# Routing and norm hand-overs of a four-layer gated network: bias products, address loads and half-by-half norms in another order

## The chip, the cores and the metric

The kernel runs on one core of one Trainium2 chip. A core has five engines that run their own instruction lists and meet through semaphores: TensorE (PE; weight loads are shown apart as PEld), VectorE (DVE), ScalarE (ACT), GpSimd (POOL) and SyncE (SP), which here only starts DMAs. The metric is the time of one execution on the device, in microseconds (us), less is better. "Issue" in a chain is time in which an engine waited for nothing that the profile shows; a q behind an engine's name (PEldq) is its sequencer, which reads instructions, waits, and fills registers.

## What is computed

A batch of 4 x 256 = 1024 tokens of width D = 128 goes through four layers in float32, each a cross-attention and a feed-forward part, both behind a norm and a gate:

```python
for l in range(4):
    x = x + tanh(g_xattn[l]) * xattn[l](layernorm(x), ctx)      # all four attend to the same 1024 context tokens
    x = x + tanh(g_ffn[l]) * ffn[l](layernorm(x))
# ffn[1], top-1 of 8 experts, F = 512:
expert = argmax(feats @ centroids.T); alpha = sigmoid(sum(feats * centroids[expert]))
h = norm(feats) * g[e] + b[e]; y = feats + relu(h @ W1[e].T + b1[e]) @ W2[e].T + b2[e]
out = alpha * y + (1 - alpha) * feats
# xattn[2]: softmax attention without weights; ffn[2]: a linear layer
y = x @ int4_rounded(kernel) + bias + (x @ a) @ b
# xattn[3]: perceiver attention, norms of latents and context with weights
# ffn[3], top-2 of 8 experts, F = 512, and a shared expert, FS = 256:
y = sum over the two chosen e of weight_e * ((silu(x @ gate[e]) * (x @ up[e])) @ down[e])
out = y + (silu(x @ sh_gate) * (x @ sh_up)) @ sh_down
```

## The kernel before

The 1024 tokens lie in eight tiles of 128, two halves of four tiles. Each engine has one program, in which the work of all layers is written out by hand in the order in which it is to run, with semaphore waits between engines; nothing is reordered later. `stream(n, k)` puts n products of the identity with itself on TensorE, whose results nobody reads; each is two passes in float32.

**A norm** (number n) is split in `norm_sums` (statistics and variance of one half on VectorE), a power on GpSimd (L304), `norm_tiles` (two Newton steps and the normalisation of one half's four tiles on VectorE, L278 to L284), four transposes per half on TensorE (`norm_pe`, L327) and an eviction per half on ScalarE (L338 or L340). Norm 5 stands ahead of the int4 layer: there VectorE adds the attention's second half (`last_att`, L1315), and only after both halves' sums does both halves' tiles. TensorE then does both halves' transposes, and the layer's products for all tokens (`tokens_pe`, L359). VectorE then, half by half, forms the low part of the last layer's normalised context (`context_low`, L883), adds the bias (`quantised`, L2525) and the residual, and takes the sums of norm 6. `wide_first_values_pe` (L215 to L217) needs both context_lows.

**The top-1 layer** (`f1_pe`, `f1_dve`) sorts tokens by expert. TensorE forms the logits and, with `rank_products` (L1645 to L1650), each token's rank. VectorE gets from these the position of each token (`place`, L1848), and the expert of each of 15 sorted tiles (`table`). A TensorE product (L1712) turns the positions into row numbers, which `who` copies out; GpSimd then fetches the rows of each tile with an indirect DMA (L1774). The experts' output bias, weighted (`weighted`, L1861), is a transpose (L1715), a ScalarE copy and two products (L1720). Then a loop over 15 tiles: `slot_back` transposes a fetched tile (L1681), `up` (L1686), `turn` (L1693), `output` (L1701). The weights of a tile's expert stand at an address that is only known now; `find` loads such addresses from a table in SBUF into an engine's registers, one instruction for a group of values:

```python
n = min(span, tiles - j)
for k, (at, most) in groups.items():
    _, values = nc.values_load_multi_w_load_instructions(
        tab_t[0:1, at + j:at + j + n], engines=[engine], ...)
```

**The top-2 layer** (`f3_pe`) does the same with 23 sorted tiles and two table products (L2091, from the spots L2266); two tiles of the shared expert run ahead, the others after. TensorE holds two addresses per tile: of the high part of the up weights and of the low part and the down weights. `find` loads them with `span` = 23, so in two instructions, ahead of the loop. In the loop, TensorE does for each tile one `slot_back` (L2044), `up` (L2057 to L2060), `turn` (L2068) and `output` (L2078); two tiles are under way at any time.

Of the kernel before, what the change touches and what calls it, by code (L numbers as in the profile page):

```python
# [137 lines left out]
def build(nc, x, ctx_tok, ctx_t, mask, small, wa0, wf0, wb1, wf1, sel, wb3, wf3, spreads, route_in, out):  # L138
    stack = ExitStack()
    with stack:  # L140
# [165 lines left out]
        def stream(n, k=1):  # L306

            for _ in range(n):
                nc.tensor.matmul(ps[:, k, 0:P], ident, ident, start=True, stop=True)  # L309

        def norm_pe(pe, n, m, src=xn, k=6):
            if n == 3:
                stream(23, 4)
            elif n in (2, 6):

                for h in range(2):
                    pe.wait_ge(s_ve, 2 * n + h + 1)
                    stream((6, 2)[h], 6)
            elif n in (4, 5, 7):
                stream(6)  # L320
                for h in range(2):
                    pe.wait_ge(s_ve, 2 * n + h + 1)
                    stream(6)
            for h in range(2):
                for t in range(4 * h, 4 * h + 4):
                    pe.wait_ge(s_xn, NT * n + t + 1)
                    last = nc.tensor.transpose(ps[:, k + h, (t % 4) * P:(t % 4 + 1) * P], src[:, t, :], ident)  # L327
                last.then_inc(s_xt, 1)
                if n == 3 and h == 0:
                    stream(3, 4)  # L330

# [1340 lines left out]
        def f1_pe(pe, m):  # L1672
# [23 lines left out]
            def output(j):  # L1696
# [5 lines left out]
                                            raw_a[:, bass.ds(where[j, "raw"] + (512 + f * P), P)], start=f == 0, stop=f == NF - 1)  # L1702
                last.then_inc(M["o"].sem, 1)

            logits_pe(xf, col("centroids"), 5, ready=2 * m + 1)
            stream(4, 4)
            rank_products(pe, 0)
            stream(9, 4)
            for t in range(NT):
                if t % 4 == 0:  # L1710
                    pe.wait_ge(s_spots, t // 4 + 1)
                last = nc.tensor.matmul(ps[:, 7, 256:256 + TABLE1], n_spot[:, t, :], n_b[:, t, :], start=t == 0, stop=t == NT - 1)  # L1712
            last.then_inc(s_who, 1)
            pe.wait_ge(s_hw, 1)
            nc.tensor.transpose(ps[0:E * NT, 2, 0:P], n_hw, ident).then_inc(s_ht, 1)  # L1715
            pe.wait_ge(s_tab, 3)
            find(where, 0, TILES1, mybir.EngineType.PE, {"raw": (0, (E - 1) * W_F1)}, TILES1)
            pe.wait_ge(s_hs, 1)
            for h in range(2):
                nc.tensor.matmul(bank(2 + h), n_hs, col("b2blocks", h * HALF, HALF)[0:E * NT, :], start=True, stop=True).then_inc(s_b2, 1)  # L1720
            pe.wait_ge(ld["f1"], 16)
            stream(8, 4)
            slot_back(0)
            slot_back(1)
            up(0)
# [75 lines left out]
        def f1_dve(dve, order):  # L1801
# [92 lines left out]
            second_factors()  # L1894
            choose()
            row_weights()
            place()
            table()
            weighted()
            who()  # L1900
            where = {}
            tokens_in(dve, order, 3, xn)
# [132 lines left out]
        def f3_pe(pe, m):  # L2035
# [2 lines left out]

            experts = {}

            def slot_back(j):
                loaded_slot(pe, 1, j)
                at("xl", j)
                nc.tensor.transpose(ps[:, 7, 0:P], slots[:, j, 0:D], ident).then_inc(M["xs"].sem, 1)  # L2044

            def up(q):
                b = q % 2
                j, t = kind(q)
                if j is None:
                    at("af", q - 1)  # L2050
                    last = nc.tensor.matmul(bank(b), xf[:, t * P:(t + 1) * P], sh_up, start=True, stop=True)
                else:
                    at("af", q - 1)
                    at("xl", j + 1)
                    hi, lo = experts[j, 0], experts[j, 1]
                    for n in range(2):
                        nc.tensor.matmul(bank(b + 2 * n), m_xh[j % 2], split_r[:, bass.ds(hi + 512 * n, 512)], start=True, stop=False)  # L2057
                        nc.tensor.matmul(bank(b + 2 * n), m_xh[j % 2], up_lo[:, bass.ds(lo + 512 * n, 512)], start=False, stop=False)
                    for n in range(2):
                        last = nc.tensor.matmul(bank(b + 2 * n), m_xl[j % 2], split_r[:, bass.ds(hi + 512 * n, 512)],  # L2060
                                                start=False, stop=True)
                last.then_inc(M["up"].sem, 1)
# [21 lines left out]
            up(0)  # L2084
            up(1)
            rank_products(pe, 1)
            stream(20, 4)
            for k in range(2):
                pe.wait_ge(s_spots, k + 3)
                for t in range(NT):  # L2090
# [4 lines left out]
            for q in range(FRONT):  # L2095
# [2 lines left out]
                output(q)  # L2098
                if q + 2 < FRONT:
                    up(q + 2)  # L2100
            stream(6, 4)
            pe.wait_ge(s_tab, 5)
            find(experts, 0, TILES, mybir.EngineType.PE, {0: (0, max(UP_AT)), 1: (TABLE, (E - 1) * W_F3)}, TILES)
            slot_back(0)
            slot_back(1)
            pe.wait_ge(s_ul, 2 * E)
# [357 lines left out]
        def _(dve):  # L2464
# [45 lines left out]
            def first_att():  # L2510
                dve.wait_ge(A["att"].sem, A["att"].at(1, NG, -1))
                tokens_in(dve, order, 4, a_att, (0,))
                norm_sums(dve, order, 5, 0, res)

            def last_att(h):
                dve.wait_ge(A["att"].sem, A["att"].at(1, NG, 0))
                tokens_in(dve, order, 4, a_att, (h,))

            small_dve(dve, order, 1, lambda: None, (second_weights, first_att))
            norm_dve_tokens(dve, order, 5, res, xn, None, last_att, 1)  # L2520

            def quantised(h):
                dve.wait_ge(s_rt, 2 * 2 + h + 1)
# [3 lines left out]
                tokens_in(dve, order, 5, xn, (h,))  # L2527

            for h in range(2):
                context_low(dve, 5, h)  # L2530
                quantised(h)
                norm_sums(dve, order, 6, h, res)
            for h in range(2):
# [8 lines left out]
        def _(pe):  # L2542
# [14 lines left out]
            small_pe(pe, 1, 4)  # L2557
            context_pe(pe)
            norm_pe(pe, 5, 6, k=4)
            pe.wait_ge(s_qw, 1)  # L2560
            tokens_pe(pe, xf, q_w[:, :], ((s_xf, 2 * 6 + 1), (s_xf, 2 * 6 + 2)))
            pe.wait_ge(s_xs, 2 * splits(5) + 2)
            wide_first_values_pe(pe, 1)
            norm_pe(pe, 6, 7, k=4)
# [150 lines left out]
```

## Time and profile before

| | us |
|---|---|
| median of three runs | 712.06 (711.5 to 714.8) |
| the profiled execution | 716.35 |
| its span, first to last instruction | 714.5 |
| TensorE busy in the span | 654.8 (92%) |
| VectorE busy | 468.8 (66%) |
| ScalarE busy | 343.2 (48%) |
| GpSimd busy | 244.4 (34%) |
| TensorE's mean granted clock | 0.964 of full |

The rows below are of the profiled execution, and their times count from the start of its span; what is not in the span, 1.85 us, lies around it. The chain that ended last is followed back from the last instruction, at each step to what released it. Busy shares are means over layers with different limits, so the chain and the timelines of a stretch say more than they do.

### The profile page before, as it was taken

The numbers are of one execution on the slowest core, as the hardware profiler recorded it, in microseconds if no ns is written. First come the engines' busy times: TensorE is split into PE (matmuls) and PEld (weight loads), VectorE is DVE, ScalarE is ACT, GpSimd is POOL, SyncE is SP. The second block draws the span as 40 slices with busy tenths as digits, with TensorE's granted clock in tenths as the row PEclk, the third lists the DMA queues.
The fourth block names the chain that finished last, engine by engine and source line by source line (L and its number), as shares of the span: only waits on it lengthen the run. The fifth ranks groups of instructions, "written<-read, shape, count | busy, mean of one in ns | idle before, by whom it ended". The sixth has DMA issues, their size and how long they took to land.

```text
span 714.5 us, 13445 instructions
## 1 busy us (share of the span) xinstructions
PE 654.8 (92%) x5071; PEld 477.8 (67%) x5071; DVE 468.8 (66%) x1001; ACT 343.2 (48%) x566; POOL 244.4 (34%) x221
## 2 busy tenths in 40 slices
PE   5999888999999999989989999789999988989996
PEld 4656545667566775776787555576676757868884
DVE  6688776668776755665635898777856558634444
ACT  4367643223666555123422686646656552224442
POOL 4000011001436464235740000124676476057741
PEclk9999997999999999988999999999999999789999
DMA  8300000006011302011239000000203020211112
GB/s 330 164 2 1 1 1 0 1 1 249 2 31 32 90 2 61 1 35 37 47 118 406 1 1 2 1 1 1 62 1 90 14 48 1 60 35 40 44 29 91
DMA packets 12818, 38.13 MB, mean 53 GB/s; under 512 B 2163, under 2 KB 8666, under 8 KB 11220
## 3 DMA queue, kind: packets, MB, share of 16 engines
q1 hardware_dynamic: 9268, 32.64, 13.8%
q0 software_dynamic: 2432, 4.11, 2.8%
q8 instruction: 42, 0.69, 0.4%
q10 hardware_dynamic: 1056, 0.52, 0.3%
q14 instruction: 20, 0.16, 0.1%
HBM read 33.47 MB, written 4.71 MB: 53 GB/s over the span
## 4 chain that ended last, share of the span: by engine, by line
PE 69%; DVE 14%; issue 6%; ACT 4%; POOL 4%; DMA 2%; POOLq 0%; ACTq 0%; DVEq 0%; SPq 0%
PE banks L974 6%; PE banks L962 4%; PE banks L215 4%; PE banks L481 4%; PE banks L539 4%; PE banks L217 3%; PE banks L2078 3%; PE banks L216 3%; PE banks L1011 3%; PE banks L309 3%; DVE work L766 2%; PE banks L1460 2%; POOL work L1157 2%; PE banks L456 2%; PE banks L1686 2%
## 5 line engine op out<-in xcount | busy, mean ns | idle before, releaser
L1157 POOL TENSOR_TENSOR work<-work 128x512 f32<-128x512 f32 x64 | 85.3, 1341 | 97.9 <-ACT work L1119 97.9
L766 DVE TENSOR_REDUCE work<-banks 128x2 f32<-128x512 f32 x128 | 84.6, 688 | 24.3 <-PE banks L481 17.8
L304 POOL TENSOR_TENSOR ln_rstd<-ln_var_eps,minus_half_and_newton 128x4 f32<-128x4 f32 x16 | 17.5, 1096 | 169.7 <-DVE ln_var_eps L270 161.0
L974 PE MATMUL banks<-work 128*64 128x256 f32 x512 | 64.1, 388 | 4.0 <-ACT work L1119 3.5
L962 PEld LDWEIGHTS banks<-work_split 64*128 64x128 f32 x768 | 47.7, 186 | 12.6 <-issue 7.2
L974 PEld LDWEIGHTS banks<-work 128*64 128x64 f32 x512 | 32.8, 136 | 32.4 <-ACT work L1119 16.5
L962 PE MATMUL banks<-work_split 64*128 64x256 f32 x768 | 54.1, 287 | 0.2
L309 PE MATMUL banks<-small_operands 128*128 128x128 f32 x358 | 48.1, 295 | 3.5 <-DVE ln_var_eps L270 3.5
L1217 DVE TENSOR_TENSOR work_split<-banks,work_split 128x512 fp32r<-128x512 f32 x32 | 22.0, 686 | 44.0 <-ACT work_split L1099 43.9
L1119 ACT ACTIVATE work<-work,small_operands 128x1024 f32<-128x1024 f32 x32 | 36.8, 1150 | 28.6 <-DVE work L1229 28.1
L309 PEld LDWEIGHTS banks<-small_operands 128*128 128x128 f32 x358 | 46.3, 211 | 6.3 <-DVE ln_var_eps L270 4.3
L1229 DVE SCALAR_TENSOR_TENSOR work<-banks,score_floor,raw_b 128x1024 f32<-128x1024 f32 x32 | 39.6, 1278 | 11.6 <-PE banks L962 11.6
L1233 DVE TENSOR_SCALAR work<-banks 128x1024 f32<-128x1024 f32 x32 | 37.6, 1217 | 12.2 <-PE banks L962 12.2
L2298 DVE TENSOR_TENSOR work<-work,banks 128x512 f32<-128x512 f32 (+1 forms) x31 | 19.1, 618 | 39.6 <-ACT work L2135 38.6
L1119 ACT ACTIVATE work<-work 128x1024 f32<-128x1024 f32 x32 | 33.9, 1059 | 22.3 <-DVE work L1233 21.4
L481 PE MATMUL banks<-work_split 32*128 32x256 f32 x152 | 36.9, 324 | 5.5 <-DVE work L766 5.3
L702 ACT ACTIVATE work<-banks 128x1024 f32<-128x1024 f32 x32 | 31.2, 1023 | 13.7 <-PE banks L523 13.0
L481 PEld LDWEIGHTS banks<-work_split 32*128 32x128 f32 x152 | 22.8, 183 | 22.0 <-ACT work L702 8.0
L215 PE MATMUL banks<-normed_t_high,work_split 128*128 128x512 f32 x50 | 29.7, 593 | 4.2 <-DVE normed_t_low L354 1.9
L702 ACT ACTIVATE raw_a<-banks 128x1024 f32<-128x1024 f32 x32 | 33.2, 1048 | 0.5 <-PE banks L523 0.5
L2135 ACT ACTIVATE work<-banks 128x512 f32<-128x512 f32 (+1 forms) x31 | 16.7, 542 | 34.1 <-PE banks L2060 27.9
L523 PE MATMUL banks<-work_split 32*128 32x256 f32 x256 | 32.0, 322 | 1.1 <-ACT work L702 1.1
(373 smaller groups left out, 1597.4 us busy)
## 6 DMA issues: line engine op xcount, KB each, us to landing
raw_b<-in_wf SPq DMA_DIRECT2D x1, 6528.0 KB, 24.6
raw_a<-in_wf SPq DMA_DIRECT2D x1, 4096.0 KB, 12.6
raw_b<-reciprocal_rows SPq DMA_DIRECT2D x6, 512.0 KB, 5.8
raw_a<-reciprocal_rows SPq DMA_DIRECT2D x6, 512.0 KB, 5.7
raw_a<-in_wf SPq DMA_DIRECT2D x1, 2048.0 KB, 14.6
raw_b<-in_wb SPq DMA_DIRECT2D x1, 2048.0 KB, 18.5
raw_a<-in_wb SPq DMA_DIRECT2D x1, 2048.0 KB, 9.7
small_operands<-in_small SPq DMA_DIRECT2D x1, 1386.0 KB, 10.6
```

The lines of the kernel that those rows point to most:

```text
L215: nc.tensor.matmul(o, w[0], m[0], start=start, stop=False)
L309: nc.tensor.matmul(ps[:, k, 0:P], ident, ident, start=True, stop=True)
L481: last = nc.tensor.matmul(ps[:, 7 - n % 2, e * S:(e + 1) * S], a_y[a_rows(j), t * P:(t + 1) * P], half(a_ky, x % 4)[a_rows(j), pair * S:(p ...
L523: last = nc.tensor.matmul(ps[:, j, kb * S:(kb + 1) * S], half(a_ky, x % 4)[a_rows(j), b * S + kb * P:b * S + (kb + 1) * P], half(a_yf, x % ...
L702: nc.scalar.activation(a_p[u], bank(2 * (u % 2), 2), ACT.Exp, scale=float(1.0 / np.sqrt(np.float32(DH8)))).then_inc(A["p"].sem, 1)
L766: nc.vector.tensor_reduce(a_nm[:, t:t + 2, j], bank(7 - n % 2).rearrange("p (e k) -> p e k", e=2), AX.X, ALU.max, negate=True).then_inc(A[ ...
L962: last = nc.tensor.matmul(ps[:, 2 * (g % 2) + h, kb * S:(kb + 1) * S], w_k[kt][rows, keys], w_q[qt][rows, b * S:(b + 1) * S], start=n == 0 ...
L974: last = nc.tensor.matmul(ps[DH * h:DH * (h + 1), 4, (b % 2) * S:(b % 2 + 1) * S], w_v[:, 2 * b + kb, (2 * p + h) * DH:(2 * p + h + 1) * D ...
L1119: nc.scalar.activation(p, p, func, bias=bias, scale=0.125).then_inc(W["p"].sem, 1)
L1157: nc.gpsimd.tensor_tensor(w_ps[g % 2].rearrange("p (h q) -> p h q", h=2), v[:, :, 0, :], v[:, :, 1, :], ALU.add).then_inc(W["ps"].sem, 1)
L1229: ins = nc.vector.scalar_tensor_tensor(out=v, in0=s, scalar=w_floor, op0=ALU.max, op1=ALU.min, in1=cap[:, g % 4, :, :].rearrange("p k q -> ...
L1233: ins = nc.vector.tensor_scalar(v, s, -8.0 * CLIP, 8.0 * CLIP, ALU.max, ALU.min)
```

## The change

In the top-1 layer, `weighted` moves ahead of `place` on VectorE, and on TensorE the bias's transpose and its first product go ahead of the table product, the second behind it, in front of the address load; stream counts go from 9 to 2 + 2 and from 8 to 3. In the top-2 layer, the addresses are loaded by `address(j)`, for two tiles at a time, from inside `up`: two instructions for every even tile, 24 in all, in place of two ahead of the loop; stream counts go from 20 to 9 and from 6 to 3 + 3. Around the int4 layer, VectorE does half 0's tiles before it adds the attention's second half, and both context_lows before half 1's tiles; TensorE does transposes and products half by half, with 10 and 3 stream products between and without the waits for the variances.

```diff
+        def norm_half_pe(pe, n, h, src, k):
+            for t in range(4 * h, 4 * h + 4):
+                pe.wait_ge(s_xn, NT * n + t + 1)
+                last = nc.tensor.transpose(ps[:, k + h, (t % 4) * P:(t % 4 + 1) * P], src[:, t, :], ident)
+            last.then_inc(s_xt, 1)
+
         def norm_pe(pe, n, m, src=xn, k=6):
...
-            elif n in (4, 5, 7):
+            elif n in (4, 7):
                 stream(6)
                 for h in range(2):
                     pe.wait_ge(s_ve, 2 * n + h + 1)
                     stream(6)
             for h in range(2):
-                for t in range(4 * h, 4 * h + 4):
-                    pe.wait_ge(s_xn, NT * n + t + 1)
-                    last = nc.tensor.transpose(ps[:, k + h, (t % 4) * P:(t % 4 + 1) * P], src[:, t, :], ident)
-                last.then_inc(s_xt, 1)
+                if n == 5:
+                    norm_half_pe(pe, n, h, src, k)
+                    stream((10, 3)[h])
+                    pe.wait_ge(s_qw, 1)
+                    pe.wait_ge(s_xf, 2 * m + h + 1)
+                    tokens_half(xf, q_w[:, :], h)
+                    continue
+                norm_half_pe(pe, n, h, src, k)
...
+            def output_bias(h):
+                nc.tensor.matmul(bank(2 + h), n_hs, col("b2blocks", h * HALF, HALF)[0:E * NT, :], start=True, stop=True).then_inc(s_b2, 1)
+
             logits_pe(xf, col("centroids"), 5, ready=2 * m + 1)
             stream(4, 4)
             rank_products(pe, 0)
-            stream(9, 4)
+            pe.wait_ge(s_hw, 1)
+            nc.tensor.transpose(ps[0:E * NT, 2, 0:P], n_hw, ident).then_inc(s_ht, 1)
+            stream(2, 4)
+            pe.wait_ge(s_hs, 1)
+            output_bias(0)
+            stream(2, 4)
             for t in range(NT):
...
             last.then_inc(s_who, 1)
-            pe.wait_ge(s_hw, 1)
-            nc.tensor.transpose(ps[0:E * NT, 2, 0:P], n_hw, ident).then_inc(s_ht, 1)
+            output_bias(1)
             pe.wait_ge(s_tab, 3)
             find(where, 0, TILES1, mybir.EngineType.PE, {"raw": (0, (E - 1) * W_F1)}, TILES1)
-            pe.wait_ge(s_hs, 1)
-            for h in range(2):
-                nc.tensor.matmul(bank(2 + h), n_hs, col("b2blocks", h * HALF, HALF)[0:E * NT, :], start=True, stop=True).then_inc(s_b2, 1)
             pe.wait_ge(ld["f1"], 16)
-            stream(8, 4)
+            stream(3, 4)
...
             row_weights()
+            weighted()
             place()
             table()
-            weighted()
             who()
...
+            def address(j):
+                if j == 0:
+                    pe.wait_ge(s_tab, 5)
+                find(experts, j, TILES, mybir.EngineType.PE, {0: (0, max(UP_AT)), 1: (TABLE, (E - 1) * W_F3)}, 2)
+
...
                 else:
+                    address(j)
                     at("af", q - 1)
                     at("xl", j + 1)
                     hi, lo = experts[j, 0], experts[j, 1]
...
             rank_products(pe, 1)
-            stream(20, 4)
+            stream(9, 4)
...
-            stream(6, 4)
-            pe.wait_ge(s_tab, 5)
-            find(experts, 0, TILES, mybir.EngineType.PE, {0: (0, max(UP_AT)), 1: (TABLE, (E - 1) * W_F3)}, TILES)
+            stream(3, 4)
+            address(0)
+            stream(3, 4)
             slot_back(0)
...
                 norm_sums(dve, order, 5, 0, res)
+                norm_tiles(dve, order, 5, 0, res, xn)
...
             small_dve(dve, order, 1, lambda: None, (second_weights, first_att))
-            norm_dve_tokens(dve, order, 5, res, xn, None, last_att, 1)
+            last_att(1)
+            norm_sums(dve, order, 5, 1, res)
+            context_low(dve, 5, 0)
+            context_low(dve, 5, 1)
+            norm_tiles(dve, order, 5, 1, res, xn)
...
             for h in range(2):
-                context_low(dve, 5, h)
                 quantised(h)
                 norm_sums(dve, order, 6, h, res)
...
             norm_pe(pe, 5, 6, k=4)
-            pe.wait_ge(s_qw, 1)
-            tokens_pe(pe, xf, q_w[:, :], ((s_xf, 2 * 6 + 1), (s_xf, 2 * 6 + 2)))
             pe.wait_ge(s_xs, 2 * splits(5) + 2)
             wide_first_values_pe(pe, 1)
```

## Rows read from the trace of the kernel before

**Rows 1.** The page: the chain that ended last, by engine.
```profile
PE 69%; DVE 14%; issue 6%; ACT 4%; POOL 4%; DMA 2%; POOLq 0%; ACTq 0%; DVEq 0%; SPq 0%
```

**Rows 2.** Chain around the top-1 routing: start us, us, what.
```profile
312.10 0.45 PE banks L1650 x2
...
317.62 1.20 issue
318.82 3.75 PE banks L1720 x4
322.57 3.41 PE banks L309 x16
...
331.02 0.63 PE banks L1693 x4
```

**Rows 3.** Timeline there, GpSimd, then TensorE: start us, us, instructions.
```profile
318.05 1.53 POOL L1774 DMA_INDIRECT work<-token_rows,row_of_slot  x1 [10.71 <-issue]
319.88 0.99 POOL L1774 DMA_INDIRECT work<-token_rows,row_of_slot  x1 [0.30 <-issue]
...
315.72 1.04 PE L1712 MATMUL banks<-normed_t_low,normed_t_high 128*128 128x16 f32 x8
```

**Rows 4.** Line 1774, 310 to 345 us: its DMAs from issue to landing.
```profile
DMA to landing us min/median/max: 2.5/2.9/4.4
```

**Rows 5.** Line 1634: duration ns min/median/max, first and last start us.
```profile
L1634 PEldq TENSOR_LOAD <-weights_of_tile x3: 1766/2087/2102, 317.0 to 627.4; - x3
```

**Rows 6.** Window: us, busy by engine (instructions), clock, DMA share, GB/s.
```profile
319.00:322.50 3.50, 3.50 (x5) 0.95 (x5) 0.00 (x0) 0.00 (x0) 2.59 (x4) 0.50 0.15 38
```

**Rows 7.** Timeline of VectorE, norm 5 and the quantised layer.
```profile
453.99 0.26 DVE L788 RECIPROCAL work<-banks 128x16 f32<-128x16 f32 x1 [2.76 <-PE banks L552]
...
461.55 0.69 DVE L2525 TENSOR_TENSOR normed_tokens<-banks,small_operands 128x512 f32<-128x512 f32 x1 [0.80 <-PE banks L359]
...
465.06 0.68 DVE L2525 TENSOR_TENSOR normed_tokens<-banks,small_operands 128x512 f32<-128x512 f32 x1
...
470.19 1.11 DVE L284 TENSOR_SCALAR normed_tokens<-residual,ln_mean_var,ln_rstd 128x128 f32<-128x128 f32 x4
...
472.90 0.43 DVE L353 CAST normed_t_high<-normed_t 128x512 fp32r<-128x512 f32 x1 [1.59 <-ACT normed_t L340]
```

**Rows 8.** Timeline of TensorE, then GpSimd, same stretch.
```profile
465.19 0.39 PE L215 MATMUL banks<-work_split,context_t_high 128*128 128x256 f32 x1 [2.79 <-DVE context_t_low L883]
...
456.96 1.09 POOL L304 TENSOR_TENSOR ln_rstd<-ln_var_eps,minus_half_and_newton 128x4 f32<-128x4 f32 x1 [4.65 <-DVE ln_var_eps L270]
```

**Rows 9.** Window, same stretch.
```profile
465.20:469.00 3.80, 3.80 (x19) 3.80 (x20) 3.56 (x16) 1.19 (x2) 1.67 (x2) 0.55 0.00 0
```

**Rows 10.** Chain around the start of the top-2 routing.
```profile
615.45 6.30 PE banks L309 x40
621.75 1.70 PE banks L2091 x16
...
627.28 2.29 issue
...
631.25 0.56 PE banks L2057
```

**Rows 11.** Windows: the top-2 loop's start and the rest of it.
```profile
629.30:636.00 6.70, 5.65 (x14) 4.27 (x15) 1.47 (x4) 1.32 (x4) 4.38 (x5) 0.50 0.32 57
...
636.00:696.00 60.00, 60.00 (x401) 53.08 (x400) 27.38 (x62) 29.01 (x64) 35.56 (x35) 1.00 0.15 34
```

**Rows 12.** Timeline of VectorE in the top-2 routing.
```profile
619.46 1.22 DVE L2266 TENSOR_TENSOR normed_t_low<-routing_constants,work 128x1024 fp32r<-128x1024 f32 x1
...
621.91 0.35 DVE L2273 TENSOR_TENSOR work<-work,routing_constants 128x192 f32<-128x192 f32 x1
```

**Rows 13.** Lines 892 and 2057, TensorE, inside one tile of the loop.
```profile
L892 PEldq EVENT_SEMAPHORE  x2: 51/51/51, 654.7 to 654.8; - x2
...
L2057 PEld LDWEIGHTS banks<-weights_high,context_t_low x1: 190/190/190, 656.6 to 656.6; 128*128 128x128 f32 x1
```

## The prediction

> **What bounds the kernel now.** I read the page first: the chain of work that ended last lies 69% on TensorE (PE), 14% on VectorE (DVE) and 6% on "issue", time in which an engine waits for nothing that the profile shows [rows 1]. So an edit pays where it shortens a hand-over on that chain, and costs whatever it adds in front of a TensorE that is always busy. I then read the chain over the change's three places.
>
> *A, the start of the top-1 routing.* The chain waits 1.20 us of issue, then runs the two bias products (four passes, 3.75 us), then 16 stream passes (3.41 us), and only then, at 322.57 + 3.41 = 325.98, brings slot 0 back [rows 2]. GpSimd fetched that slot at 318.05, 1.53 us long, 0.99 later ones [rows 3]; fetches land a median 2.9 us after issue [rows 4]. So the slot was there some five microseconds before TensorE asked. The issue is the load of 15 addresses into TensorE's registers: 1.77 us at 317.0 [rows 5]. The granted clock is 0.50 (1.2 of 2.4 GHz) from 319 to 322.5, although TensorE is busy throughout [rows 6].
>
> *B, norm 5 and the quantised layer.* VectorE idles 2.76 us before the last attention half is normalised, then does everything of both halves; the bias add L2525 starts at 461.55, the second at 465.06, the norm's tiles end at 471.30, and VectorE then idles 1.59 us for ScalarE until L353 at 472.90 [rows 7]. TensorE idles 2.79 us until 465.19, for VectorE's context_low (L883) [rows 8], and its clock is 0.55 in the 3.8 us after [rows 9].
>
> *C, the start of the top-2 routing.* 40 stream passes (6.30 us) stand before the 16 table products (1.70), then slot 0 lands at 627.28, then TensorE's sequencer still loads addresses: 2.29 us of issue [rows 10]. These are two loads of 23 values, 2.09 and 2.10 us [rows 5]. After that comes the loop over 23 tiles: from 636 to 696 TensorE is busy 60.00 of 60.00 us at full clock [rows 11]. Nothing there gives time back: a shift before the loop, or a stall in it, reaches the end one for one.
>
> **A, step by step.** The bias weights (weighted, one small operation; the one of 0.35 us [rows 12] bounds it) move ahead of place() on VectorE, where it waits for TensorE's rank products anyway; if that cover were gone they would cost those 0.35 us. TensorE now does, after the rank products end at 312.55 [rows 2], the transpose (two passes), bias product 0 (half of 3.75, 1.9) and eight stream passes at half clock (a pass is 3.41/16 = 0.213 us, so transpose and streams are 2.1, some of it under the wait for ScalarE's copy): until 316.3. The table products, 1.04 us at full clock now and done at 316.8 [rows 3], start later and, at half clock, take eight passes of 0.21, 1.7: done at 318.05. So the fetch comes 1.2 us later, 319.25, and slot 0 lands about 321.95. Bias product 1, the 15-value load (1.77, now under that product) and six stream passes end before that. The first tile thus starts 4.0 us earlier (325.98 to 321.95). But until now it found a full clock; started right behind bias passes at half clock, it runs at half for about as long as C's loop did (below, 4.8 us), which gives back 2.4 us, and the later slots come every 1.30 us [rows 3], each now 1.2 later. By hand the second turn (L1693, 331.02 [rows 2]) comes at 330.1: gain 0.9. Bounds: 0.5 loss (slots late, half clock longer) to 3.1 gain (4.0 less 0.9 for one late slot, full clock).
>
> **B.** Half 0's tiles (Newton steps and four normalisations, 1.7 us) go into VectorE's idle 2.76 us. After the second half's sums, at 456.9, VectorE does context_low twice, waits until 458.05 for GpSimd's power (1.09 us from 456.96 [rows 8]) and does half 1's tiles, again 1.7; half 0's tokens and product are done by then. So it reaches L2525 at 459.95 instead of 461.55. The second L2525 came 3.51 us after the first with a context_low between; that has L2525's shape, 128x512, and so some 0.6, and without it the second comes 2.9 later, at 462.85 instead of 465.06: 2.2 gained. From the second L2525 to the end of the tiles are 6.24 us as before: 469.1. Since TensorE has its context_low from 458 on, it does the values' 24 passes at 461.75 to 464.6, and the transposes no longer stand behind its streams, so the 1.6 us until L353 fall too: 3.8 in all. Against that: TensorE then waits some 4 us with little to do, and where it idled 2.79 us its clock fell to half for 3.8 us [rows 8, 9]. I take off 1.3 of a possible 2.8: gain 2.5, bounds 1.0 and 3.8.
>
> **C, the start.** 18 stream passes at the half clock's 0.213 us end at 619.3; the 40 ended at 621.75. The table products then wait for VectorE's spots (second half 619.46 + 1.22 [rows 12]) and end at 621.6; VectorE, in order, is free for who() after L2273, 622.26 [rows 12]; slot 0 lands 1.25 us earlier, 626.03. The loads of address(0), now two values each, run before that, hidden. Slot 1 lands 1.3 us after slot 0 [rows 3], and its hand-over and transpose (two passes) take 0.65, so the first product stands at 628.0 instead of 631.25 [rows 10]: gain 3.2. The clock is 0.50 until 636 now [rows 11] and I let it stay so for as long. Bounds: 2.6 (the second fetch late) and 5.7 (full clock: half of 4.8 us more).
>
> **C, the loads in the loop.** Instead of 2 there are 24 loads, each of two values (the last two of one), in pairs before every even tile's up(). The trace has no such load. From 15 to 23 values it rises by 0.33 us [rows 5], 0.041 a value; carried down to two values, 1.23 us. Lower bound 0.24 (in proportion), upper 1.77. I take 1.23, as both shapes lie on that line and most of their time can't be per value. A pair with its gap is 2.53 us. What hides it is TensorE's sequencer running ahead: in a steady tile its last wait before up() is at 654.7 to 654.8 while the first weights load of that up() starts at 656.6 [rows 13]. A pair from 654.8 ends at 657.35; the wait and register work behind it (0.25) bring the weights to 657.6, so up() is 1.0 late, less 0.1 for the transpose pass in front of it: 0.9. Behind it in TensorE's queue stand up, turn and output of the tile, for which ScalarE and VectorE wait. The waits of the next up() tie the sequencer to the tile again, so the lead is the same at each pair. Eleven pairs remain after address(0) (tiles 2 to 22); the first lies under half clock, whose longer passes hide it: 10 x 0.91 = 9.1 us lost. Bounds: 0 (pair under 1.6 us, a load under 0.78) and 19.8 (1.77 us each).
>
> A page speaks for the low end: the Trainium skill, "DMA: Bandwidth & Descriptors", section "Latency and other measured facts", gives a floor of about 600 ns for a tensor load. An estimate from it, 1.26 us a pair, would hide the loads and give the sum of the first rival. No run here shows a load on TensorE under 1.77 us [rows 5].
>
> **Constants.** Of "fewer constants" the diff shows only smaller stream counts, priced above; nothing else.
>
> **Sum.** -0.9 - 2.5 - 3.2 + 9.1 = +2.5. The profiled execution took 716.35 us (span 714.5, 1.85 around it), 4.3 over the median of 712.06; its own sum is 718.85, and on the median 714.6.
>
> **Rivals.** (1) *The loads are hidden.* A load of two costs 0.78 us or less, the loop is as before: 712.06 - 6.6 = 705.5. For it: the price is extrapolated far. Against: 15 to 23 values barely change it. It decides at 1.11 us a load, where the loss eats the gain. (2) *The loads are dearer*, 1.5 to 1.77 us (a fixed fetch, with two queued in a row): 14.4 to 19.8 lost, 720 to 725. Against: the slope. (3) *The clock stays up* in all three places, the upper gains 3.1 + 3.8 + 5.7 against 9.1: 708.6. Against: rows 6, 9 and 11 show it down. (4) *The starts give little*, the lower ends (-0.5, 1.0, 2.6) with the loads at 9.1: 718.1.
>
> **Chances.** Forecast 0.42 (its own range 711.5 to 717.5, a load of 1.1 to 1.35 us), rival 1 0.25, rival 2 0.12, rival 3 0.11, rival 4 0.10. The bound of half a per cent is 3.6 us: faster is under 708.5, slower over 715.6. Faster: 0.24 of rival 1 and half of rival 3, 0.30. Slower: 0.16 of the forecast's, rival 2 and 0.08 of rival 4, 0.36. Same: the rest, 0.34. The range takes in rivals 1, 3 and 4 and leaves out most of rival 2 and the edge of 1: 705.0 to 719.0.
>
> **What would show it.** A pair of loads at 1.2 us each after every second slot_back, with TensorE idle 0.9 us in front of even tiles' L2057 (or none, rival 1); a first loop product 3.2 us earlier than 631.25 by the same clock; L353 earlier by 2.5; L1693 by 0.9. Loads under 0.8 us or over 1.5, or a full clock after the starts, would make the forecast wrong.

## The result and the profile after

The changed kernel takes 703.94 us (median of seven runs, 702.25 to 709.01), the one before 712.2 beside it: a ratio of 0.9898, interval 0.9869 to 0.9927, so 5 to 9 us faster. On another chip, in twelve runs, it was 706.46 against 711.11: 0.994, interval 0.9899 to 0.998. The forecast was 714.6 in a range of 705.0 to 719.0; the first rival, hidden loads, gave 705.5.

The price on which everything hung stands in line 1644 (1634 before [rows 5]): duration in ns, minimum, median and maximum.

```profile
L1644 PEldq TENSOR_LOAD <-weights_of_tile x25: 304/543/1773, 312.8 to 678.5; - x25
```

A load of two values takes 0.54 us, not the 1.23 of the forecast; the 1.77 is the top-1 layer's load of 15. In the loop, from tile 4 on, the pair ends before it is missed. Lines 1644 and 2077 in one steady tile, as [rows 13] show it for before:

```profile
L1644 PEldq TENSOR_LOAD <-weights_of_tile x2: 537/538/538, 632.7 to 633.3; - x2
```
```profile
L2077 PEld LDWEIGHTS banks<-weights_high,context_t_low x1: 190/190/190, 634.5 to 634.5; 128*128 128x128 f32 x1
```

The second load ends at 633.3 + 0.54 = 633.9 and the tile's first weights load starts at 634.5, just behind the tile before. From tile 10's first product to the last one there are 34.99 us in both kernels' profiles. Tile 2, the first with loads in the loop, is the exception:

```profile
L1644 PEldq TENSOR_LOAD <-weights_of_tile x2: 537/538/539, 621.8 to 622.4; - x2
```
```profile
621.96 0.27 PE L2063 MATMUL banks<-small_operands,work 128*128 128x128 f32 x1
623.17 0.49 PE L2077 MATMUL banks<-weights_high,context_t_low 128*128 x1 [0.94 <-DVE work L2318]
```

TensorE stands idle for 0.94 us until this product, which comes 0.26 us after the second load's end (622.91). The operation named in the brackets ended at the same moment, but it is tile 1's, and by the program `up` of tile 2 needs only tile 0's, done at 621.41. In front of tile 2 TensorE has five transpositions queued and no output product yet, so the loads have little to hide behind. All six profiles with these pairs show it, 0.94 to 0.97 us, and no other idle time of TensorE within the loop.

The chain at the top-1 start (start us, us, what), to be held against [rows 2]:

```profile
309.57 2.00 PE banks L1716 x2
...
312.73 1.52 PE banks L1730 x8
...
317.29 2.54 DMA work<-token_rows,row_of_slot
...
319.88 0.48 PE banks L1691
```

The table product L1730 now takes 1.52 us at half clock, the second fetch leaves GpSimd at 317.29, and its landing at 319.84, no longer TensorE's own products, sets the first tile.

The norms around the int4 layer, VectorE and then TensorE, against [rows 7, 8]:

```profile
454.39 0.69 DVE L2550 TENSOR_TENSOR normed_tokens<-banks,small_operands 128x512 f32<-128x512 f32 x1
...
457.29 0.68 DVE L2550 TENSOR_TENSOR normed_tokens<-banks,small_operands 128x512 f32<-128x512 f32 x1
...
464.78 0.43 DVE L363 CAST normed_t_high<-normed_t 128x512 fp32r<-128x512 f32 x1 [0.17 <-ACT normed_t L350]
```
```profile
455.64 1.13 PE L369 MATMUL banks<-quant_weights,normed_t 128*128 128x128 f32 x8
456.52 0.37 PE L215 MATMUL banks<-work_split,context_t_high 128*128 128x256 f32 x1
```

L2550 (L2525 before) starts twice 2.90 us apart instead of 3.51, and TensorE's values start while VectorE still works on them, with no 2.79 us of idle ahead. The start of the top-2 layer on TensorE, against [rows 10]:

```profile
604.21 2.23 PE L309 MATMUL banks<-small_operands 128*128 128x128 f32 x18
608.58 1.06 PE L2111 MATMUL banks<-context_t_high,normed_t_high 128*128 128x24 f32 x8 [2.14 <-DVE normed_t_high L2286]
609.72 1.75 PE L2111 MATMUL banks<-context_t_high,normed_t_low 128*128 128x24 f32 x8
...
614.72 2.46 PE L309 MATMUL banks<-small_operands 128*128 128x128 f32 x12
617.02 0.27 PE L2063 MATMUL banks<-small_operands,work 128*128 128x128 f32 x1
...
618.40 0.49 PE L2077 MATMUL banks<-weights_high,context_t_low 128*128 x1
```

The two table products stand 2.14 us behind the streams, waiting for VectorE; the first loop product comes at 618.40, and the three stream products ahead of slot 0 (half of the x12 passes) end only at 617.0.

### The profile page after: what moved, and what is told of

Read it like the earlier page. It is cut to its first block, busy times and chain, and to the rows that moved or that the text cites. A ratio compares the mean times of both kernels' runs of the same rounds, so it can differ in the third digit from the quotient of the medians.

```text
span 701.0 us, 13365 instructions
## 1 busy us (share of the span) xinstructions
PE 644.8 (92%) x5019; PEld 467.5 (67%) x5019; DVE 468.8 (67%) x1001; ACT 343.6 (49%) x566; POOL 244.4 (35%) x221
## 4 chain that ended last, share of the span: by engine, by line
PE 68%; DVE 17%; issue 5%; ACT 4%; POOL 3%; DMA 1%; POOLq 0%; ACTq 0%; DVEq 0%; SPq 0%
PE banks L984 6%; PE banks L972 5%; PE banks L491 4%; PE banks L215 4%; PE banks L549 4%; PE banks L2098 4%; PE banks L1021 3%; PE banks L217 3%; PE banks L216 3%; DVE work L776 2%; PE banks L1470 2%; PE banks L1696 2%; PE banks L466 2%; PE banks L1000 2%; PE banks L2088 2%
## 5 line engine op out<-in xcount | busy, mean ns | idle before, releaser
L304 POOL TENSOR_TENSOR ln_rstd<-ln_var_eps,minus_half_and_newton 128x4 f32<-128x4 f32 x16 | 17.4, 1091 | 163.9 <-DVE ln_var_eps L270 157.2
L309 PE MATMUL banks<-small_operands 128*128 128x128 f32 x306 | 40.6, 289 | 3.3 <-DVE ln_var_eps L270 3.3
L309 PEld LDWEIGHTS banks<-small_operands 128*128 128x128 f32 x306 | 38.4, 203 | 7.5 <-DVE ln_var_eps L270 4.1
L1762 ACT ACTIVATE work<-banks,small_operands 128x128 f32<-128x128 f32 x60 | 17.3, 368 | 30.7 <-PE banks L1703 30.6
```

## The experiments

A kernel of this size moves by several microseconds from one execution to the next with the same code, so the times alone say little of parts of 1 to 3 us. Each kernel's trace was therefore cut at the same operations. In the table, in us, worked out from the traces: *A*, end of the top-1 rank products (L1650) to the first output product (L1701); *B1*, last reciprocal before the int4 layer (L788) to the second L353; *B2*, from there to the end of the top-2 rank products; *C1*, from there to the first loop product (L2057); *C2*, on to the first product of tile 10; *loop rest*, on to the last. Bold: the stretch has the change's code.

| profile | A | B1 | B2 | C1 | C2 | C1 + C2 | loop rest |
|---|---|---|---|---|---|---|---|
| before | 18.96 | 19.98 | 141.48 | 15.57 | 28.47 | 44.04 | 34.99 |
| before, again | 20.10 | 18.56 | 139.62 | 13.97 | 28.60 | 42.57 | 34.99 |
| A alone | **17.93** | 18.57 | 139.57 | 13.93 | 28.66 | 42.59 | 34.99 |
| B alone | 20.12 | **16.47** | 141.80 | 14.79 | 27.70 | 42.49 | 34.99 |
| C alone | 17.33 | 18.57 | 140.30 | **13.87** | **27.47** | **41.34** | **34.99** |
| split loads alone | 21.06 | 21.16 | 140.63 | **13.98** | **27.46** | **41.44** | **34.99** |
| after | **17.48** | **16.46** | 139.60 | **14.03** | **27.50** | **41.53** | **34.99** |
| after, again | **17.79** | **16.46** | 141.53 | **13.91** | **27.51** | **41.42** | **34.99** |
| after, loads unread (1) | **17.45** | **16.47** | 139.44 | **14.04** | **27.47** | **41.51** | **34.99** |
| after, loads unread (2) | **17.89** | **16.46** | 141.97 | **14.02** | **27.47** | **41.49** | **34.99** |
| after, addresses at once | **17.57** | **16.46** | 140.14 | 15.96 | 27.55 | 43.51 | 34.99 |
| after, four loads | **17.48** | **16.47** | 140.96 | 12.84 | 32.09 | 44.93 | 39.16 |
| after, sizes 2 to 8 | **17.64** | **16.47** | 141.28 | 15.07 | 31.19 | 46.26 | 39.00 |
| after, tuned starts | 16.89 | **16.47** | 141.33 | 12.65 | 28.77 | 41.42 | 34.99 |

From its first output product on, the top-1 loop takes 32.27 or 32.28 us in every profile.

**One part at a time.** Three kernels, each the one before with the diff's pieces of one place. A: `f1_pe` and `f1_dve`. B: `norm_pe`, VectorE's program and the two lines of TensorE's. C: `f3_pe`.

> Only the top-1 part of the change (bias products inside the routing). The prediction's price was a gain of 0.9 us (between a loss of 0.5 and a gain of 3.1). Reading the changed kernel's trace by landmarks (end of the rank products to the last product of the loop: 50.95 us before, 49.5 after) gives 1.5. If the parts add up, the ratio is about 0.998 to 0.999. Rival: the start is earlier by 4 us and the clock costs nothing, 3 us, 0.996.

> Only the norm and int4-layer part. The prediction: 3.8 us gained at full clock, 1.3 of it given back to a fallen clock, 2.5 net. The changed kernel's trace has the clock at 1.00 all through this stretch and L353's counterpart 3.8 us earlier against the last attention product. If the clock is what was mis-sized, this kernel is 3.8 us faster (0.9947); if it falls here too, 2.5 (0.9965).

> Only the top-2 part: streams 20 to 9, addresses loaded for two tiles in the loop. The prediction had 3.2 gained at the start and 9.1 lost to exposed loads, +5.9 us (1.008). The first rival had the loads hidden, so -3.2 (0.9955); the changed kernel's loads of two take 0.54 us, by which a pair is 1.15 us and fits in the 1.6 us that the sequencer is ahead, so -2.7 to -3.2 is expected by that theory, and no idle TensorE before even tiles.

Measured: A 710.8 against 711.22, ratio 0.9987 (0.9957 to 1.0016); B 709.6, 0.9961 (0.9927 to 0.9995); C 708.41, 0.9984 (0.9946 to 1.0022). Alone, only B stands clear of no change by its interval; the three ratios multiply to 0.993, and the whole change had 0.994 in its twelve runs. The stretches say more: C alone has no idle TensorE in its loop but for 0.94 us at tile 2 and is 1.2 us shorter than the shortest C1 + C2 of the old code, B's stretch is 2.1 us shorter than the usual 18.57.

**How far a stretch moves by itself.** The kernels before and after once more, unchanged.

> The kernel before once more, for its profile: how far the two starts move from one execution to the next without any change. If the granted clock decides them, the stretch from rank products to the first top-1 output lies between 17.3 and 20.1 us and that to the first top-2 loop product between 13.9 and 15.6, while the quantised stretch (last top-1 output to the second L353) stays within 0.2 of 110.1.

> The changed kernel once more, on the chip of the others of this call, for the parts alone to be compared with. If the parts add up, their medians (A 0.9987, B 0.9961, C 0.9984) give 0.993, some 706; its first measurement was 0.9898. Its profile is a second sample of each stage: after the rank products 14.0 us to the first top-2 loop product and 17.5 to the first top-1 output, if these don't vary with the clock as the kernel before's did (13.9 to 15.6 and 17.3 to 20.1 with the same code).

With the old code A lies between 17.33 and 21.06, as expected and beyond. But B1 did not stay: 18.56, 19.98 and 21.16 are the same code. The granted clock tells them apart. Windows (us, busy by engine, clock, DMA share, GB/s) of the kernel before, once more, through its int4 layer, whose first execution shows 0.55 in [rows 9]:

```profile
460.00:473.00 13.00, 10.01 (x76) 8.60 (x74) 11.57 (x44) 4.42 (x8) 2.46 (x2) 1.00 0.00 0
```

Here the clock stays at full and the layer takes 1.4 us less. The same in the changed kernel, first and second profile:

```profile
438.00:475.00 37.00, 32.14 (x282) 23.54 (x281) 31.21 (x97) 22.61 (x37) 6.99 (x6) 1.00 0.00 1
```
```profile
446.00:467.00 21.00, 17.84 (x147) 14.15 (x148) 18.31 (x76) 12.90 (x23) 4.48 (x4) 1.00 0.00 1
467.00:472.00 5.00, 5.00 (x22) 3.62 (x23) 3.68 (x6) 2.38 (x4) 0.00 (x0) 0.66 0.00 0
```

The new order takes 16.46 to 16.47 us for B1 in all nine profiles with it, at full clock (in one, sizes 2 to 8, the clock falls half a microsecond before the end). In five of the nine, that one among them, it falls there or just behind, in B2, as here from 467 to 472.

**Are the loads hidden, and by what?** In the changed kernel, every pair of loads is made four, all read.

```diff
+            experts, second = {}, {}
...
                 find(experts, j, TILES, mybir.EngineType.PE, {...}, 2)
+                find(second, j, TILES, mybir.EngineType.PE, {...}, 2)
...
                     for n in range(2):
+                        hi, lo = (experts, second)[n][j, 0], (experts, second)[n][j, 1]
```

> The changed kernel with four loads of two values before every second up(), all of them read: the second copy addresses the second half of the up weights. (Two kernels run before, one with the pair loaded twice, one with nine loads after the last product, left the added values unread, and the compiler dropped those loads: they were the changed kernel again.) Four loads of 0.54 with their gaps are 2.35 us. If the sequencer is ahead by the 1.6 us of the prediction, the first weights load of the up() is 0.75 us late, ten times over, and the loop (first up() to last) is 7 to 8 us longer than the changed kernel's 62.5. Rival: the sequencer's lead is not what hides them (loads run beside other work in any number), then the loop stays 62.5.

Measured: 713.76 against 711.55 of the kernel before, ratio 1.0127 (1.0043 to 1.0211). The loads of one tile and the product behind them, with TensorE's idle time before it in brackets:

```profile
L1644 PEldq TENSOR_LOAD <-weights_of_tile x4: 532/546/551, 641.4 to 643.2; - x4
```
```profile
643.14 0.27 PE L2064 MATMUL banks<-small_operands,work 128*128 128x128 f32 x1
643.99 0.49 PE L2078 MATMUL banks<-weights_high,context_t_low 128*128 x1 [0.58 <-issue]
```

TensorE, its transposition done, waits 0.58 us for nothing but its own sequencer. First up() product to last: 32.09 + 39.16 = 71.25 us instead of 62.49, 8.8 more. By the first products of neighbouring tiles, nine pairs (tiles 4 to 20) cost 0.80 to 0.91 us each, and the four single values of tile 22 cost nothing. At tile 2 the two added loads (1.19 us with their gaps) cost 1.21 us: there nothing hides a load, and TensorE's idle time is 2.15 us, for 0.94 in the changed kernel. Four loads of 0.54 last 2.35 us, about as long as the pair of 2.53 that the prediction assumed, and cost about what it charged for it (0.91). The lead of the sequencer was right, but for tile 2.

Two kernels that were to try this first had loads whose values nobody read (loads unread 1 and 2 in the table):

```diff
-                find(experts, j, TILES, mybir.EngineType.PE, {...}, 2)
+                for again in range(2 if j else 1):
+                    find(experts if again == 0 else {}, j, TILES, mybir.EngineType.PE, {...}, 2)
```

> The changed kernel with each pair of address loads in the loop done twice, so four loads of two values before every second up(), 2.3 to 2.4 us at the 0.54 us measured. If the sequencer's lead is the 1.6 us of the prediction, TensorE is idle 0.8 us in front of ten even tiles and the kernel is 8 us slower than the changed one. Rival: the lead is longer or the loads overlap, then no stall shows and the time is the changed kernel's within 1 us.

```diff
             output(ALL - 1)
+            for n in (1, 2, 3, 4, 6, 8, 12, 16, 23):
+                nc.values_load_multi_w_load_instructions(tab_t[0:1, 0:n], engines=[mybir.EngineType.PE], ...)
```

> The changed kernel with nine address loads of 1, 2, 3, 4, 6, 8, 12, 16 and 23 values after TensorE's last product, read nowhere: the price of one by its size. The prediction's line (1.15 + 0.041 a value) would give 1.2, 1.23, 1.27, 1.31, 1.4, 1.48, 1.64, 1.8, 2.1. What the changed kernel's trace shows (one value 0.30, two 0.54, 15 1.77, 23 2.09) asks for a steep start, near 0.24 a value for the first ones, that flattens before 15.

Their traces hold 25 loads on TensorE like the changed kernel, because the added ones were dropped when they were compiled; they answer nothing on loads and are two more samples of it (704.03 in four runs; 708.25 in one).

**The price by size.** The 23 addresses in groups of 2, 3, 4, 6 and 8.

```diff
-                find(experts, j, TILES, mybir.EngineType.PE, {...}, 2)
+                at_most = {0: 2, 2: 3, 5: 4, 9: 6, 15: 8}.get(j)
+                if at_most is not None:
+                    ...
```

> The changed kernel with the 23 tiles' addresses loaded in pairs of loads of 2, 3, 4, 6 and 8 values (before tiles 0, 2, 5, 9 and 15): the price of a load by its size. On the prediction's line a load of 3 to 8 values would take 1.27 to 1.48 us. If the start is steep, 0.24 a value as from one value (0.30) to two (0.54), then 0.78, 1.0, 1.4 to 1.5, and 1.6 or less for 8. TensorE should then be idle in front of the tile's up() by twice the load less 1.6 us: nothing at 3 values, 0.4 at 4, 1.3 at 6.

Pairs of 3, 4, 6 and 8 values, one row each (ns, as above), and the first product behind the pair of six:

```profile
L2061 PEldq TENSOR_LOAD <-weights_of_tile x2: 770/772/773, 627.9 to 628.8; - x2
...
L2061 PEldq TENSOR_LOAD <-weights_of_tile x2: 1001/1024/1048, 636.5 to 637.6; - x2
...
L2061 PEldq TENSOR_LOAD <-weights_of_tile x2: 1466/1466/1467, 648.5 to 650.0; - x2
...
L2061 PEldq TENSOR_LOAD <-weights_of_tile x2: 1933/1970/2008, 667.0 to 669.1; - x2
```
```profile
651.75 0.49 PE L2084 MATMUL banks<-weights_high,context_t_low 128*128 x1 [1.23 <-DVE context_t_low L2315]
```

(The releaser in the brackets is the semaphore that came last by the profile; the loads, 648.5 to 651.5, lie before the product.) TensorE is idle for 0.35 us behind the pair of four and 1.23 behind that of six, as expected; behind the pair of three it is 1.15, where nothing was expected, as this pair stands at tile 2. From tile to tile, the pairs of four, six and eight (2.11, 2.99 and 4.00 us long) cost 0.59, 1.48 and 2.46 us, each its length less 1.5: that is the lead. Behind the pair of eight the clock fell as well, and the next tile took 4.43 us instead of 2.85:

```profile
671.30:674.70 3.40, 3.40 (x10) 2.72 (x11) 0.00 (x0) 0.45 (x1) 1.02 (x1) 0.50 0.17 39
```

In this kernel the first pair is loaded inside `up` of tile 0 (621.98), where TensorE waits 1.26 us for it, so its C1 and C2 say nothing of the start. By size, loads took 0.30, 0.54, 0.77, 1.02, 1.47 and 1.97 us for one, two, three, four, six and eight values: 0.23 to 0.24 a value on some 0.07. Eight cost more than the 1.77 of 15; why is not shown. The line through 15 and 23 values says nothing of the small loads.

**Where the split pays.** The changed kernel with all 23 addresses loaded at `address(0)`, and the kernel before with nothing but the split.

```diff
-                find(experts, j, TILES, mybir.EngineType.PE, {...}, 2)
+                find(experts, j, TILES, mybir.EngineType.PE, {...}, TILES)
```

> The changed kernel, with the top-2 addresses loaded at the same early place (after three stream products), but all 23 at once, two loads of 2.1 us as in the kernel before; nothing in the loop. If splitting the loads is worth something, it is because 4.2 us of loads hold up the second three stream products and slot 0's transpose: from 613.75 they would end at 617.95 where the streams now begin at 614.7, and the first loop product comes 1.5 to 2 us later than in the changed kernel. Rival: the slots land late enough to hide it, then within 0.5 us of the changed kernel and the address split is worth nothing.

```diff
             stream(6, 4)
-            pe.wait_ge(s_tab, 5)
-            find(experts, 0, TILES, mybir.EngineType.PE, {...}, TILES)
+            address(0)
...
+                    address(j)
                     at("af", q - 1)
```

> The kernel before with one edit: the top-2 addresses loaded two at a time at the place where 23 were loaded at once; its stream products (20 and 6) stay. From rank products to the tenth tile's first product (the start and the first ten tiles together) the kernel before took 42.5 to 44.0 us in four profiles, the changed one 41.3 to 41.5 in five. If the split load is what the top-2 part gives, this kernel lies at 41.3 to 42; if the shorter streams give it, it stays at 42.5 to 44. On the time it is 1 to 2 us, which the runs can hardly tell.

With the addresses at once, TensorE's timeline shows the loads as issue in the middle of the stream:

```profile
618.68 1.49 PE L309 MATMUL banks<-small_operands 128*128 128x128 f32 x6
622.02 0.91 PE L309 MATMUL banks<-small_operands 128*128 128x128 f32 x6 [1.85 <-issue]
622.76 0.27 PE L2063 MATMUL banks<-small_operands,work 128*128 128x128 f32 x1
...
624.15 0.79 PE L2077 MATMUL banks<-weights_high,context_t_low 128*128 x1
```

C1 + C2 is 43.51, 2.0 more than in the changed kernel, within the old code's 42.5 to 44.0. With the split alone it is 41.44, within the new code's 41.3 to 41.5. So the split is what C gives, and the shorter streams are worth nothing that these profiles show, one of each kernel.

The gain is not an earlier first product: with the split alone C1 is 13.98, and with the old code it was 13.93 to 13.97 in two profiles and 14.79 and 15.57 in the others. It lies in tile 0, which takes 1.5 us to tile 1's first product in the seven profiles with loads of two values (the tuned starts aside), and 1.8 to 2.8 in the five with the addresses at once, where it runs at half clock in part or throughout (its first product lasts 0.79 us here, 0.49 in the changed kernel). Why the clock is back earlier with the split is not shown. Tile 2's first product comes 2.07 us after tile 1's here and 3.25 in the changed kernel: by this one profile the loads at tile 2 cost 1.2 us.

The whole times can't tell parts of 1 to 2 us: with the addresses at once 707.88 (0.9944, 0.9909 to 0.9979), beside the changed kernel's 0.994; with the split alone 713.48 (1.0001, 0.9963 to 1.0039), in whose profile A and B1 fell on the long side, 21.06 and 21.16.

**A better version?** Both bias products behind the table product, no streams ahead of slot 0 in either layer.

```diff
-            stream(2, 4)
-            pe.wait_ge(s_hs, 1)
-            output_bias(0)
-            stream(2, 4)
+            stream(4, 4)
...
+            pe.wait_ge(s_hs, 1)
+            output_bias(0)
             output_bias(1)
...
-            stream(3, 4)
             slot_back(0)
...
             address(0)
-            stream(3, 4)
```

> The changed kernel with three edits that its trace asks for: both top-1 bias products behind the table product (the first stands before it now, while VectorE's spots are done 1.2 us earlier than the table product starts), no stream products between the address load and slot 0 in the top-1 layer, and none there in the top-2 layer (they end 617.0, slot 0 landed before 615.5). If the slots then set both starts, the stretch to the first top-1 output falls from 17.5 to 16.3 us and that to the first top-2 loop product from 14.0 to 12.8, 2 to 2.4 us in all. Rival: with less for TensorE to do, the clock stays or falls to half for longer and gives the gain back; then the two stretches and the first ten tiles (27.5 us) show it.

Measured: 707.5 against 711.55 of the kernel before, ratio 0.9983 (0.9943 to 1.0022); against the changed kernel's 0.994 and 0.9898 nothing is gained. The starts do come earlier: C1 is 12.65, and A 16.89, 0.6 under the shortest with the change's code. But the top-2 loop then starts at half clock, here against the changed kernel:

```profile
617.00:623.00 6.00, 5.22 (x16) 3.90 (x16) 0.78 (x4) 1.21 (x4) 4.47 (x6) 0.50 0.19 44
```
```profile
617.00:631.00 14.00, 12.25 (x73) 9.89 (x72) 5.11 (x12) 5.86 (x14) 7.57 (x8) 1.00 0.20 40
```

C2 is 28.77 instead of 27.5, and C1 + C2 is 41.42, the changed kernel's own. At the top-2 start the rival held.

## Why the prediction failed

**The step that failed is the price of a load.** "I take 1.23, as both shapes lie on that line and most of their time can't be per value": between 15 and 23 values it isn't, but below 8 nearly all of it is. A load of two takes 0.54 us, a pair with its gap 1.14 (0.54 twice and 0.06 between), under the 1.6 us of lead; the term of +9.1 us, for the pairs of tiles 4 to 22, is 0. That is the first rival, by its own condition (0.78 us or less). The forecast fell with this term; without it, its own sum is the rival's 705.5. The lower bound, in proportion, was 0.24: the right price lay between, nearer to that end. The page drawn on beside it was on the right side in effect, but its floor isn't one: the Trainium skill, "DMA: Bandwidth & Descriptors", section "Latency and other measured facts", has about 600 ns, and one value took 304 here. The Trainium skill's "Runtime: NRT & Kernel Launch", section "Instruction fetch mechanics", has about 200 ns a register; up to eight values the trace comes near it, with 230 to 240, and from 15 to 23, with 41, it does not.

**The lead and its cost were right from tile 4 on, and wrong at tile 2.** Four loads, 2.35 us, cost 0.80 to 0.91 us; by the prediction's own arithmetic (2.35 + 0.25 against 1.8, less 0.1) it is 0.7. Of the first pair in the loop the prediction said that it "lies under half clock, whose longer passes hide it", and priced it at nothing. The clock there was full, there was no lead, and TensorE waited 0.94 us: the one pair that the forecast gave away is the one that cost something.

**A, 0.9 forecast.** Between the old code's five profiles (mean 19.5) and the new one's eight (mean 17.65) lie 1.9 us, but the old code alone reaches from 17.33 to 21.06; in the two profiles first compared it is 1.5. The mechanism was as described: fetch 1.45 us later after the rank products (6.95 against 5.50, forecast 1.2), first tile set by the slots, half clock until 14 to 16 us after the rank products. But slot 0 came 3.15 us earlier (transposed 10.13 after the rank products instead of 13.28) and not 4.0, of which 0.2 is a slip: 319.25 and a landing of 2.9 give 322.15. And the first up() waits for slot 1 too, whose transposition stands ahead of it on TensorE (the L1691 at 319.88 in the chain above); the prediction went by slot 0 alone. Both orders run much of this at half clock, the old one too, here in its second profile, from 318 on, and the new one in its first:

```profile
318.00:325.00 7.00, 6.25 (x21) 3.98 (x20) 0.41 (x1) 0.00 (x0) 5.48 (x6) 0.55 0.18 43
325.00:332.00 7.00, 6.52 (x22) 3.41 (x23) 3.97 (x8) 1.40 (x5) 2.39 (x3) 0.72 0.15 33
```
```profile
309.00:323.00 14.00, 12.41 (x32) 6.86 (x32) 6.68 (x21) 0.03 (x1) 6.02 (x6) 0.50 0.18 44
323.00:326.00 3.00, 2.54 (x14) 1.41 (x13) 2.12 (x5) 1.14 (x4) 2.39 (x3) 0.97 0.29 54
```

The old order's seven microseconds from 325, at 0.72, hold its first tiles; the new order's first tile starts inside the half-clock time as well, and so its gain is smaller than the 3.15 us by which its slot is earlier. Where the old clock came back early, as in C alone (17.33), there is no gain at all.

**B, 2.5 forecast of a possible 3.8.** The dates came out: the second L2525 was put 8.86 us after the reciprocal and came 9.0 after it, the first L353 15.1 and 15.1. The size was mixed from two causes. Up to that first L353 the old code takes 18.9 us in the one profiled execution, whose clock fell in that stretch, and 17.4 in the three at full clock: of the 3.8 us, 2.2 are the order's own (17.4 to 15.1) and 1.5, put down to the 1.6 "until L353", were the price of that fall. The fall that I charged comes, in five profiles of nine, behind the stretch. With B2, old code against new, the mean gain is (19.37 + 140.32) - (16.46 + 140.89) = 2.3 us; that this lies near the 2.5 is luck.

**C's start, 3.2 forecast.** 1.5 us by the means (42.9 to 41.45). Without the first profile's 44.04 it is 1.1. The first loop product came 14.0 after the rank products and not 12.6, as stream products of the change itself stand ahead of slot 0 and run at half clock; with those gone it is 12.65, and the clock takes it back. The 3.2 were counted from the one execution in which the old code took 15.57; two others took 13.93 and 13.97. What was gained lies in tile 0's clock, which the prediction held at half "for as long", less the wait at tile 2.

**Sum.** 1.9 + 2.3 + 1.5 = 5.7 us by stretches, against 5 to 9 and 1.4 to 7.2 by the two intervals of the times. The forecast had 6.6 for these three. B1 of the old code and of the new, and C1 + C2 with the addresses at once and in pairs, are apart in every profile; A and B2 move by as much by themselves as the change is worth, so their shares rest on means of a few profiles. How the clock chooses between its courses was not settled.

## What to carry to other kernels

Price a small register load by the smallest ones that a trace holds, not along a line through large ones; and an extrapolation that alone decides the sign deserves the whole width between its bounds. A load in a loop is free while it ends before the engine's queue runs dry: measure that lead from the last wait to the first instruction it holds up, and do so at the loop's first turns as well, where less work is queued. Read a stretch in more than one execution before its idle time is counted as a gain: the part that comes from the clock isn't there in the next.

## What the runs showed of the hardware

Register loads on TensorE took 0.30 us for one value, 0.23 to 0.24 more, on average, for each further one up to eight (1.97), and then 1.77 for 15 and 2.09 for 23: from eight to 15, more values took less time. In the steady loop, loads cost their length less 1.5 us, at four lengths from 2.11 to 4.00 us. The granted clock takes different courses through the same code: the old int4 stretch took 18.56 to 18.57 us in three executions at full clock, and 19.98 and 21.16 in two in which it fell to 0.50. Taking stream products away moved the first tile 1.4 us forward and its clock down, to the same end.
